# One ring of eight for an adjacency block and its low part, in a GNN layer with a top-2 expert FFN

**Profile.** One profiled execution on the slowest core, in us unless ns is written; L12 is line 12 of the kernel. 1 busy time (PEld: TensorE's weight loads), 2 busy tenths in 40 slices (PEclk: granted clock), 3 DMA queues, 4 the chain that ended last, 5 costly groups with the idle time before them and its releaser, 6 DMA issues.

```text
span 1699.9 us, 26881 instructions
## 1 busy us (share of the span) xinstructions
PE 1669.3 (98%) x7485; PEld 1352.6 (80%) x7485; DVE 1465.4 (86%) x2285; ACT 1231.9 (72%) x1596; POOL 69.6 (4%) x63
## 2 busy tenths in 40 slices
PE   6999999999999999999999999999999999999997
PEld 5877888888888888888878787878888888888864
DVE  5988989898988888888888898989898989898874
ACT  4777777777777777777777777767777777777764
POOL 1000000000000000000000000000000000000000
PEclk9999999999999999999999999999999999999999
DMA  9998777777778787777777787878787787787810
GB/s 330 344 313 274 259 256 248 262 251 258 253 250 263 248 265 246 261 238 257 252 257 252 251 258 253 254 251 262 255 254 260 246 262 250 256 259 247 265 38 13
DMA packets 124638, 423.73 MB, mean 249 GB/s; under 512 B 14261, under 2 KB 19894, under 8 KB 124618
## 3 DMA queue, kind: packets, MB, share of 16 engines
q1 hardware_dynamic: 120456, 415.41, 75.2%
q10 hardware_dynamic: 3314, 5.71, 0.9%
q0 software_dynamic: 848, 2.36, 0.4%
HBM read 418.31 MB, written 5.12 MB: 249 GB/s over the span
## 4 chain that ended last, share of the span: by engine, by line
PE 93%; DVE 2%; DMA 2%; ACT 2%; issue 0%; ACTq 0%; SPq 0%; DVEq 0%
PE acc L758 20%; PE acc L760 20%; PE acc L759 20%; PE ps_z L831 4%; PE ps_z L832 4%; PE ps_y L790 4%; PE ps_z L833 4%; PE ps_y L784 3%; PE ps_y L786 3%; PE ps_y L785 3%; PE ps_w L841 2%; DMA raw<-in_adj_main 2%; PE acc L776 1%; PE ps_x L766 1%; DVE a_lo L541 1%; PE ps_g L808 1%
## 5 line engine op out<-in xcount | busy, mean ns | idle before, releaser
L541 DVE TENSOR_TENSOR a_lo<-raw,a_hi 128x1000 fp32r<-128x1000 f32 (+1 forms) x800 | 930.8, 1183 | 135.0 <-ACT a_hi L389 130.1
L389 ACT ACTIVATE a_hi<-raw 128x1000 fp32r<-128x1000 f32 (+1 forms) x800 | 801.3, 1026 | 226.0 <-PE acc L760 194.1
L758 PE MATMUL acc<-a_hi,h_hi 128*128 128x500 f32 x1580 | 644.8, 408 | 8.0 <-DVE a_lo L541 6.9
L760 PE MATMUL acc<-a_hi,h_lo 128*128 128x500 f32 x1580 | 615.5, 390 | 0.0
L759 PE MATMUL acc<-a_lo,h_hi 128*128 128x500 f32 x1580 | 613.1, 388 | 0.0
L758 PEld LDWEIGHTS acc<-a_hi,h_hi 128*128 128x128 f32 x1580 | 297.6, 188 | 79.5 <-issue 20.8
L759 PEld LDWEIGHTS acc<-a_lo,h_hi 128*128 128x128 f32 x1580 | 297.4, 188 | 66.2 <-issue 12.9
L760 PEld LDWEIGHTS acc<-a_hi,h_lo 128*128 128x128 f32 x1580 | 296.5, 188 | 60.8
L454 ACT ACTIVATE g_sb<-ps_z,b_sb 128x500 f32<-128x500 f32 x320 | 198.5, 672 | 88.8 <-DVE gs_lo L678 83.4
L678 DVE TENSOR_TENSOR gs_lo<-g_sb,gs_hi 128x500 fp32r<-128x500 f32 x240 | 151.8, 674 | 38.9 <-PE ps_y L786 37.6
L669 DVE TENSOR_TENSOR g_sb<-ps_w,g_sb 128x500 f32<-128x500 f32 x240 | 151.2, 672 | 7.8 <-ACT g_sb L454 7.8
(11 more groups left out here) (121 smaller groups left out, 1059.6 us busy)
## 6 DMA issues: line engine op xcount, KB each, us to landing
raw<-in_adj_main SPq DMA_DIRECT2D x780, 500.0 KB, 4.4
xr_sb<-in_xR SPq DMA_DIRECT2D x20, 250.0 KB
x_sb<-in_xT SPq DMA_DIRECT2D x20, 250.0 KB, 2.7
out<-r_sb ACTq DMA_DIRECT2D x20, 250.0 KB, 3.8
items<-in_itemT SPq DMA_DIRECT2D x13, 384.0 KB, 6.3
g_sb<-in_w POOLq DMA_DIRECT2D x4, 250.0 KB, 7.4
raw<-in_adj_rem SPq DMA_DIRECT2D x20, 31.2 KB, 2.7
r_sb<-in_w POOLq DMA_DIRECT2D x2, 250.0 KB, 7.8
```

What stands on the lines that cost most here:

```text
L389: nc.scalar.activation(a_hi[q][0:rows, 0:cols], raw[s][0:rows, 0:cols], ACT.Copy).then_inc(hi_ready, 1)
L541: nc.vector.tensor_tensor(a_lo[q][0:rows, 0:cols], raw[s][0:rows, 0:cols], val(a_hi[q][0:rows, 0:cols]), ALU.subtract).then_inc(lo_ready, 1)
L758: nc.tensor.matmul(acc[:, 0:T], w_hi, m_hi, start=(k == 0), stop=False)
L760: last = nc.tensor.matmul(acc[:, 0:T], w_lo, m_hi, start=False, stop=(k == KT))
```

**Old kernel.**

| | before |
|---|---|
| median of three runs | 1704.04 us (1703.77 to 1704.71) |
| the profiled execution, its own time | 1701.72 us |
| its span in the trace | 1699.9 us |
| TensorE matmul busy | 1669.3 us (98%) |
| VectorE busy | 1465.4 us (86%) |
| ScalarE busy | 1231.9 us (72%) |
| mean HBM traffic | 249 GB/s |
| mean granted TensorE clock | 0.999 |

**Task.**

```python
# x: 10000 x 128, adj: 10000 x 10000, all float32
def gnn(user_feat, item_feat, adj, W_item, b_item, W_user, b_user):
    h = item_feat @ W_item.T + b_item
    b = user_feat @ W_user.T + b_user
    return relu(adj @ h + b)

def ffn(x, gate_w, gate_b, W1, b1, W2, b2):          # 8 experts, hidden 256
    probs = softmax(x @ gate_w + gate_b)
    cw = the two largest probs of a token, 0 elsewhere
    return sum over e of cw[:, e] * (gelu(x @ W1[e] + b1[e]) @ W2[e] + b2[e])

x = x + gnn(layernorm(x), item_feat, adj, W_item, b_item, W_user, b_user)
x = x + ffn(layernorm(x), gate_w, gate_b, W1, b1, W2, b2)
```

**Modification.** The ring of `raw` has eight places in place of five. The eight `a_lo` tiles lie at the same addresses as the `raw` tiles (the inner stack gives the addresses free again when it closes, and `a_lo` takes them), so VectorE writes the low part over the block that it reads. A place is refilled once TensorE is done with the low part in it. `a_hi` stays a ring of four. SBUF holds twelve such tiles in place of thirteen. Everything that is written in terms of `RAW` moves with it: the position in pass 0 whose load waits for `pick` to be copied (the last place of the ring, now 7, was 4), and the position after which `xR` and `xT` are loaded (now 8, was 5).

```diff
-RAW = 5
+RAW = 8
 SPL = 4
...
-        raw = [sb(f"raw{s}", [P, CT * T]) for s in range(RAW)]
+
+        with ExitStack() as whole:
+            raw = [whole.enter_context(nc.sbuf_tensor(f"raw{s}", [P, CT * T], fp32)) for s in range(RAW)]
+        a_lo = [sb(f"a_lo{s}", [P, CT * T], fp32r) for s in range(RAW)]
         a_hi = [sb(f"a_hi{s}", [P, CT * T], fp32r) for s in range(SPL)]
-        a_lo = [sb(f"a_lo{s}", [P, CT * T], fp32r) for s in range(SPL)]
...
-                    sp.wait_ge(lo_ready, i * NPOS + (p - RAW + 1))
+                    sp.wait_ge(adj_used, i * NPOS + (p - RAW + 1))
...
-                nc.vector.tensor_tensor(a_lo[q][0:rows, 0:cols], raw[s][0:rows, 0:cols],
+                nc.vector.tensor_tensor(a_lo[s][0:rows, 0:cols], raw[s][0:rows, 0:cols],
                                         val(a_hi[q][0:rows, 0:cols]), ALU.subtract).then_inc(lo_ready, 1)
...
-                    m_lo = a_lo[q][:, c * T:(c + 1) * T]
+                    m_lo = a_lo[p % RAW][:, c * T:(c + 1) * T]
```

**Outcome.** The kernel needs nearly the same time, 0.31% less.

| | before | after |
|---|---|---|
| median | 1703.27 us (8 runs, 1702.26 to 1705.34) | 1698.14 us (8 runs, 1696.49 to 1700.53) |
| the profiled execution, its own time | 1701.72 us | 1698.34 us |
| its span in the trace | 1699.9 us | 1696.5 us |
| TensorE / VectorE / ScalarE busy | 1669.3 / 1465.4 / 1231.9 us | 1668.4 / 1464.3 / 1230.0 us |

The time after over the time before is 0.9969, 95% interval 0.9959 to 0.9978: 5.1 us less, between 3.7 and 7.0 us.

What follows compares the result with a forecast made beforehand. The prediction took TensorE to bound the kernel, busy without a gap from 200 to 1600 us, so only the start could move: 1704.0 - 2.2 = 1701.8 us, between 1699.6 and 1704.4 us.

Steps and rivals of the forecast that it cites:

- with 2.1 us for a position (1700 us by 800): Steady passes: the new lead still comes some 8 us before ScalarE may read, against 4.4 us to landing; no gain expected.
- the place of the load of x: Pass 0: x's two 250 KB transfers move from ahead of block 6 to behind block 8, 1.4 us at 350 GB/s.
- 20 to 50 us: The start: DMA at 0.97, TensorE loses 5.2 us in three waits for low parts; only here can the time move.
- 200 to 1600 us: Steady passes: TensorE busy without a gap, DMA engines at 0.79; nothing expected to change.
- The 2.2 us forecast for the sooner arrival of block 6: Pass 0: block 6, asked for before 12 us and ahead of x, gains 2.2 us of a 2.70 us wait.
- The 2.70 us wait: Pass 0: TensorE's third wait for a low part, at 31.81 us, hangs on block 6; 2.2 us of it counted as gained.
- The way to the other side: Start: early loads of blocks 4 to 6 crowd out pick, 3 us late, 1.5 us won back, 1705.5 us; held unlikely.
- That the subtraction, now written over its own input, costs the same: Steady passes: subtract and matmuls keep their shapes, so no change in time was expected.

**Why the prediction was wrong.**

The kernel got 5.1 us faster (1703.27 to 1698.14 us, ratio 0.9969, 0.9959 to 0.9978) where 2.2 us were forecast. The main cause is pass 1, the second of 20 passes over the adjacency matrix, which gained about 3.6 us and was taken to gain nothing. Of these, 2.4 us come from loads that may be asked for eight blocks ahead in place of five, and 1.2 us from the load of x, which stands later in the queue.

- **The step that failed: "with 2.1 us for a position (1700 us by 800)" the old lead is as good as the new, so nothing was expected outside of the start.** The average holds for passes 2 to 19, which have expert matmuls between the positions: from TensorE's 1000th to its 7000th matmul the old kernel took 1342.59 us, the changed one 1342.35 us. It doesn't hold in the first part of pass 1, where the experts haven't begun. There TensorE can take a block each 1.40 us, and the old ring of five couldn't give it: 4.9 us from issue to landing (4.4 us in the prediction) and 2.8 us until the low part was made are 7.7 us, 1.54 us for each of five places; TensorE's positions started 1.505 us apart on the mean. With the ring of eight they start 1.402 us apart. With the old lead put back in pass 1 alone that pass took 2.4 us longer (1700.82 us in all), with a lead of four 10.4 us longer (1708.03 us).
- **What the prediction didn't weigh in pass 1: the place of the load of x.** It was counted in pass 0 only. In pass 1 SyncE waits for a result of the pass before ahead of this load, and stands behind position 5 with block 6 not yet asked for (that came at 96.50 us, though its place was free at 93.95 us). The old kernel with only the load of x put behind position 8 took 1699.29 us (ratio 0.9979); its pass 1 took some 1.2 us less, and its pass 0 was as short as the change's (93.80 and 93.55 us). So this one moved load, without the ring of eight, gives a large part of the gain.
- **The evidence was within reach.** From 85 to 200 us the old kernel had 2.7 us in which TensorE ran no matmul, at 282 GB/s against 255 in the later passes. The prediction went from "20 to 50 us" straight to "200 to 1600 us".
- **Pass 0 was right in mechanism, and somewhat too large.** The 2.2 us forecast for the sooner arrival of block 6, the seventh block of the first pass, compare with 1.4 us between the means of four traces with the old order and three with the new. The 2.70 us wait went, but one of 1.7 us came at block 9, behind the loads of x and items. And what the old wait costs varies: in two of the four traces with the old order the clock fell to 0.50 behind a wait of 2.8 to 3.0 us, for another 1.3 us; against these two the change's first pass is 2.1 us shorter, against the other two 0.7 us. The prediction had no clock in it. The timed runs bear this out: at the same mean granted clock the change gains 4.0 to 4.3 us (medians of 3 to 17 runs), and the rest of the 5.1 us fits an old kernel whose clock falls more often.
- **The way to the other side didn't come: that early loads hold up `pick`, the constant matrix that the first low part waits for.** TensorE waited 2.8 us for `pick` with the change and 1.8 us in the first trace before, but also 2.4 us in a second trace of the old kernel and 3.4 us in the old kernel with x moved, neither of which asks for blocks 4 to 6 early. So up to a microsecond more can't be told from chance here.
- **That the subtraction, now written over its own input, costs the same** held: 1184 ns a block against 1183 ns. With the new ring kept but passes 0 and 1 loaded as in the old kernel, the time was 1702.50 us, ratio to before 0.9994 (0.9985 to 1.0003).

The Trainium skill, "DMA: Bandwidth & Descriptors", section "Anatomy of one DMA — SWDGE (gpsimd) path", fits one transfer of the software queue as about 2.0 us plus the bytes at 436 GB/s; for a block's 512,000 bytes that is an estimate of 3.2 us. In SyncE's queue, with several blocks under way in pass 1, the median here was 4.9 us, 1.7 us above that estimate, and the ring has to be reckoned with the measured time.

**What to carry to other kernels.**

A ring's pace is its whole loop (issue to landing, plus the work until the place is released) divided by its places, and it has to be held against the pace of the consumer in the lightest stretch, not against the average over the kernel: a prologue or a first pass without its interleaved work can be limited where a thousand later microseconds are not. A constant that sizes a ring may also place other instructions; each of them is a change of its own, and a load that waits for a late result holds up every load behind it in the same queue. Where a gain of a few microseconds is to be found in the first hundred, take two traces of the same kernel before trusting a microsecond.

**What the runs showed of the hardware.**

- A wait of TensorE for data can cost more than its length. In the old kernel, after 3.00 us of idle time the granted clock was 0.50 (1.2 GHz) for some 3 us, and the next three blocks took 1.3 us longer; after 2.70 us in another run of the same kernel it stayed at 1.00 (2.4 GHz). The Trainium skill, "TensorE: Matmul & The Clock Gate", section "HAM oscillation — how this bites in real kernels", tells of waits for data after which TensorE starts again at the low clock; these traces agree for waits of 2.8 and 3.0 us, and show one of 2.70 us after which it did not.
- The end of the program varies from run to run as well. Between 1640 and 1660 us the granted clock was 0.91 in three traces of the eight, and the stretch from TensorE's 7000th matmul to the end took 133.0 to 133.4 us in place of 131.4 to 131.7 us. The profiled run of the change was one of the three, so that the two profiled executions differ by 3.4 us and the medians by 5.1 us. All three have the new ring, but 18 of the 43 timed runs of the old kernel have a mean granted clock of 0.997 or less, which among the traces only the one with both falls has. So the fall at the end isn't the change's alone. Here are the 20 us in question, of the change and then of the old kernel with only the load of x moved:

```profile
1640.00:1660.00 20.00, 16.64 (x64) 11.31 (x64) 13.05 (x28) 11.75 (x18) 0.00 (x0) 0.91 0.04 14
```

```profile
1640.00:1660.00 20.00, 15.95 (x67) 10.43 (x66) 14.80 (x40) 12.29 (x20) 1.01 (x1) 1.00 0.04 14
```

- The steady passes repeat to the hundredth: 1342.59 us in all three traces with the old rings and 1342.35 us in all five with the new one, for 6000 matmuls.
